# A graph network on one core: a selection of the first softmax moves to ScalarE, and twenty gathers move ahead of the scatters

## The chip, the cores and the metric

The kernel runs on one core of one Trainium2 chip. The time is device microseconds of one execution. The core has five engines that run side by side, each with its own instruction stream: TensorE (PE in the profile, with PEld for its weight loads), VectorE (DVE), ScalarE (ACT), GpSimd (POOL) and SyncE (SP). SyncE only issues DMA transfers here; ScalarE and GpSimd can issue them too. All transfers run on the same 16 DMA engines. The engines wait for each other through semaphores.

## What is computed

Two layers of a graph network on 3125 nodes and 50000 edges, which are sorted by `dst`. The change touches the first layer, an attention with four heads:

```python
z = jnp.einsum('ni,hoi->nho', h, W1)
es = jnp.einsum('nho,ho->nh', z, a_s)
ed = jnp.einsum('nho,ho->nh', z, a_d)
e = _leaky(es[src] + ed[dst])
alpha = _segment_softmax(e, dst, n)
m = jax.ops.segment_sum(alpha[:, :, None] * z[src], dst, num_segments=n)
...
z2 = h1 @ W2.T
e2 = _leaky((z2 @ a2[:OUT_DIM])[src] + (z2 @ a2[OUT_DIM:])[dst])
...
a_in = jax.ops.segment_sum(feat_in[src] * iw[:, None], dst, num_segments=N)
a_out = jax.ops.segment_sum(feat_out[dst] * ow[:, None], src, num_segments=N)
```

After `z2` the first layer repeats the softmax and the sum with one head; the last two lines are the second layer's.

## The kernel before

**Units.** A tile is 125 nodes (25 tiles). A chunk is 128 edges (`EC` = 392 chunks). An item is one chunk as seen from one destination tile (`NI` = 416 items). A group is `G` = 8 items, so the softmax has `NG` = 52 groups.

**Stages on the way to the change.** The edges are loaded and the table `z_tab` of projected nodes is computed and stored. SyncE clears a large array `back` in HBM with 42 stores (`clear_back`, L386), into which GpSimd later scatters the edge weights of the second layer. Meanwhile GpSimd starts to fill a ring of `R` = 52 chunk buffers in SBUF with gathers from `z_tab` (`gather`, L1703): `AHEAD` = 32 of them, in two parts of `TURN` = 16, inside `spread_rows`. Then `firsts_out` (L1324) loads a small index array with four transfers and waits for them. Then GpSimd waits until the clearing has landed and the first cells are known (L1478), and `send_back` issues its first 168 scatters (L1489). After these it issues the remaining gathers: `ring_turn` waits, from chunk 52 on and at every fourth chunk, until the items that still used the ring place have been scaled. GpSimd takes no part in the fences between the stages.

**The first softmax** (`edge_softmax` with layer 1, named es1). Each group needs a row of 1024 local destination numbers and a row of 1024 local source numbers, in bfloat16, each copied to all 128 partitions. SyncE loads both (L732, L733) into one of `WAYS` = 4 buffers. VectorE compares each with the partition's own number (`select_key` L767 gives `sel_l`, `select_other` L774 gives `sel_o`); the result, a matrix of zeros and ones, is what TensorE multiplies with the tables of node terms (`lookups`, L796 three products for each item with `sel_o`, and L799 one with `sel_l`). VectorE masks and sums what comes back (`masked` L749, `mark` L755, `source_term` L761, `own_term` L771, `total` L778). VectorE works in the order masked(n), mark(n+1), source_term(n), select_key(n+2), own_term(n), select_other(n+2), total(n). The counters that tie the engines together: `s_selected` (a selection is made; SyncE waits for it too before it loads over the buffer of four groups earlier), `s_looked` (the lookups of a group are done) and `s_summed` (total is done; the lookups two groups later wait for it, since they share the PSUM banks). ScalarE has nothing to do in these groups.

Behind the 52 groups come scans over the edges on VectorE, a few transposes on TensorE and the exponentials on ScalarE; then the first aggregation (`aggregate_heads`, named ag1) goes through the items with the ring's chunks. Its operations are `make` (L987, L991) and `add_item` (L938) on VectorE, the scaling L968 on ScalarE and the product L1023 on TensorE. The second softmax (es2, one head) uses the same function later on.

Of the kernel before, what the change touches and what calls it, by code (L numbers as in the profile page):

```python
# [139 lines left out]
def build(nc, x, src, dst, edge_weight, edge_weight_n2, W1, a1, W2, a2, gamma, beta,  # L140
          W_in, b_in, W_out, b_out, W_x2i, b_x2i, W_h2h, out):
    ctx = ExitStack()
    with ctx:
        held = []

        def sem(name):
            held.append(nc.alloc_semaphore(name=name))
            return held[-1]
# [62 lines left out]
        part = sb("part", [128, 1])  # L211
        col = sb("col", [128, 128])
# [166 lines left out]
        AHEAD = 2 * TURN  # L379
# [324 lines left out]
        def edge_softmax(block, scope, name, H, layer, scans, unused=None):  # L704
# [20 lines left out]

            @block.sync
            def _(sp):
                sp.sem_inc(s_selected, WAYS)

                def load(n, b, r):  # L730
                    sp.wait_ge(s_selected, n + 1)
                    sp.dma_start(rows_l[:, b, :], rows_of(row_local, n)).then_inc(s_rows[b], 16)  # L732
                    sp.dma_start(rows_o[:, b, :], rows_of(row_other, n)).then_inc(s_rows[b], 16)  # L733

                staggered(sp, NG, ((load, 0),), ways=WAYS)

            @block.vector
            def _(dve):
# [24 lines left out]
                def select_key(n, b, r):  # L763

                    dve.wait_ge(s_rows[b], r * 32 + 32)
                    dve.wait_ge(s_looked, n + 1)
                    v.tensor_scalar(sel_l[:, b % 2, :], rows_l[:, b, :], part[:], None, ALU.is_equal)  # L767
# [5 lines left out]
                def select_other(n, b, r):  # L773
                    v.tensor_scalar(sel_o[:, b % 2, :], rows_o[:, b, :], part[:], None, ALU.is_equal).then_inc(s_selected, 1)  # L774
# [12 lines left out]
            def _(pe):  # L787
                pe.sem_inc(s_looked, 2)

                def lookups(n, b, tiles):  # L790
                    pe.wait_ge(s_selected, n + 1 + WAYS)
                    pe.wait_ge(s_summed, n + 1)
# [806 lines left out]
        def _(dve):  # L1599
# [16 lines left out]
            dve.sem_inc(s_ident, 1)  # L1616
            c(v.tensor_scalar(below[:], col[:], part[:], None, ALU.is_gt))
# [102 lines left out]
        with ExitStack() as inner:  # L1720
# [24 lines left out]
            @block.gpsimd  # L1745
            def _(pool):
                keys(pool)
                fetch(pool)
                cells(pool)
                firsts_sent(pool)  # L1750

                def ahead(part):
                    if part == 0:
                        pool.wait_ge(s_index, 1)
                        pool.wait_ge(flow.s_stored[0], 32)
                    for n in range(part * TURN, (part + 1) * TURN):
                        gather(z_tab, n)

                spread_rows(pool, ahead)
                firsts_out(pool)  # L1760

# [523 lines left out]
```

## Time and profile before

| | us |
|---|---|
| runs | 2404.18, 2406.79, 2406.92 (median 2406.79) |
| profiled execution: its time | 2408.98 |
| profiled execution: its span | 2407.2 |
| PE, DVE, POOL, ACT busy | 1641.8, 1527.5, 1649.8, 420.0 |
| the 52 groups of the first softmax | 178 to 352 |
| the first aggregation starts | 407 |

The profiled execution took 2.2 us more than the median, and 1.8 us of it lie outside the span. No engine is busy all the time: each stage has its own bound. The table of stretches tells for each stage how much of it an engine works, the timeline gives the start of each instruction and, in square brackets, how long its engine had been idle and what ended that, and the table of waits sums these. "issue" means that the engine waited for nothing that the profile shows. DMA issues stand as SPq, ACTq and POOLq.

### The profile page before, as it was taken

To read this page: it belongs to the slowest core of one execution; us is meant where nothing else is said; L and a number is where in the kernel's file an instruction comes from. 1 tells how busy PE (TensorE), PEld (TensorE's weight loads), DVE (VectorE), ACT (ScalarE), POOL (GpSimd) and SP (SyncE) were. 2 spreads that over 40 slices of the span, in tenths; PEclk is the share of its full clock that TensorE was granted. 3 is DMA by queue.
4 is the path that set the end of the run, shared out by engine and by line. 5 is a ranking of instruction groups with operands and counts; after the bars stand their busy time and mean duration, and the time that the engine had idled before them with its cause. 6 is when DMAs were issued, how large, how long until landed. Compare 5 with 4: busy or idle time off the path is not lost. (4 is left out here: it accounts for less than half of the span.)

```text
span 2407.2 us, 43129 instructions
## 1 busy us (share of the span) xinstructions
PE 1641.8 (68%) x8812; PEld 1195.7 (50%) x8813; DVE 1527.5 (63%) x4441; ACT 420.0 (17%) x1748; POOL 1649.8 (69%) x1732
## 2 busy tenths in 40 slices
PE   4557762565656566465665565554699999999985
PEld 3326661343434334354443333333477877878852
DVE  5649987666666667587755555557545555555556
ACT  4200003444444453300000000002100000000013
POOL 3747777677777777777777777777476666666632
PEclk9655555777777777855777777777899999999999
DMA  8998850333333320497333333331555556556533
GB/s 336 322 373 157 161 99 18 92 101 102 101 102 102 100 78 14 113 230 188 106 105 105 105 105 105 105 88 44 157 174 195 192 169 202 178 184 201 167 92 121
DMA packets 135855, 342.50 MB, mean 142 GB/s; under 512 B 39040, under 2 KB 53470, under 8 KB 126897
## 3 DMA queue, kind: packets, MB, share of 16 engines
q1 hardware_dynamic: 60944, 172.61, 23.8%
q0 software_dynamic: 71664, 159.88, 23.0%
q10 hardware_dynamic: 3088, 8.56, 1.3%
q14 instruction: 141, 1.16, 0.2%
q8 instruction: 18, 0.29, 0.0%
HBM read 275.69 MB, written 65.22 MB: 142 GB/s over the span
## 5 line engine op out<-in xcount | busy, mean ns | idle before, releaser
L1703 POOL DMA_INDIRECT ring<-z_tab,chunk_ix x784 | 753.4, 961 | 256.9 <-issue 217.2
L1119 POOL DMA_INDIRECT ag_rowb<-h_tab,ag_ixb x416 | 402.1, 967 | 186.0 <-issue 116.0
L1489 POOL DMA_INDIRECT back<-stage_bw,stage_bp x392 | 403.7, 1030 | 134.5 <-issue 123.8
L1086 PE MATMUL bank<-ring,ag_selb 128*125 x832 | 294.3, 514 | 199.3 <-DMA ring<-z_tab,chunk_ix 101.0
L938 DVE TENSOR_TENSOR acc<-acc,bank 125x261 f32 (+1 forms) x832 | 351.1, 422 | 114.5 <-PE bank L1086 106.5
L1023 PE MATMUL bank<-ag_scl,ag_selb 128*125 128x261 f32 x832 | 278.6, 483 | 197.1 <-DVE acc L938 185.4
L2126 PE MATMUL bank<-hb,block_in 125*125 125x257 f32 (+2 forms) x1400 | 364.6, 382 | 19.1 <-DMA block_in<-back 19.1
L1086 PEld LDWEIGHTS bank<-ring,ag_selb 128*125 128x125 f32 x832 | 199.3, 253 | 294.3 <-issue 256.4
L1181 DVE TENSOR_TENSOR acc<-acc,bank 125x256 f32 x416 | 175.0, 421 | 231.3 <-PE bank L1214 230.6
L1023 PEld LDWEIGHTS bank<-ag_scl,ag_selb 128*125 128x125 f32 x832 | 179.3, 232 | 269.4 <-DVE ag_selb L987 199.4
L2126 PEld LDWEIGHTS bank<-hb,block_in 125*125 125x125 f32 (+2 forms) x1400 | 263.1, 188 | 63.1 <-DMA block_in<-back 19.9
L796 PE MATMUL bank<-s_part,es_shared 125*128 125x100 bf16 (+1 forms) x2496 | 157.5, 234 | 136.3 <-DVE es_e L778 57.9
L1214 PE MATMUL bank<-ag_rowb,ag_selb 128*125 128x256 f32 x832 | 240.2, 381 | 9.1 <-DMA ag_rowb<-h_tab,ag_ixb 8.7
L968 ACT ACTIVATE ag_scl<-ring,w_all 128x64 f32 x832 | 240.3, 336 | 2.6 <-issue 2.6
L987 DVE TENSOR_SCALAR ag_selb<-col,dst_local 128x125 f32<-128x125 f32 x416 | 119.0, 286 | 175.7 <-issue 175.5
L1061 DVE TENSOR_SCALAR ag_selb<-col,dst_local,w_all 128x125 f32<-128x125 f32 x416 | 155.3, 374 | 96.0 <-issue 48.9
L796 PEld LDWEIGHTS bank<-s_part,es_shared 125*128 125x128 bf16 x2496 | 140.4, 124 | 146.3 <-issue 80.1
L1214 PEld LDWEIGHTS bank<-ag_rowb,ag_selb 128*125 128x125 f32 x832 | 154.2, 188 | 76.8 <-issue 50.7
L1169 DVE TENSOR_SCALAR ag_selb<-col,dst_local,dst_weight 128x125 f32<-128x125 f32 x416 | 148.4, 357 | 35.3 <-PE bank L1214 34.7
L966 ACT ACTIVATE ag_scl<-w_all 128x5 f32 (+1 forms) x416 | 82.3, 198 | 264.0 <-PE bank L1023 248.9
L991 DVE TENSOR_TENSOR ag_scl<-ring,w_all 128x128 f32 (+1 forms) x416 | 118.5, 285 | 1.7 <-issue 0.5
L1394 PE MATMUL bank<-key_part,ident_h 98*128 98x512 f16 x198 | 88.3, 551 | 19.1 <-SPq L181 9.9
(329 smaller groups left out, 1688.9 us busy)
## 6 DMA issues: line engine op xcount, KB each, us to landing
block_in<-back SPq DMA_DIRECT2D x25, 1750.0 KB, 9.9
back<-w_all SPq DMA_DIRECT2D x42, 1024.0 KB
es_shared<-row_local SPq DMA_DIRECT2D x104, 256.0 KB
es_shared<-row_other SPq DMA_DIRECT2D x104, 256.0 KB
ring<-z_tab,chunk_ix POOLq DMA_INDIRECT x784, 2.8
ag_rowb<-h_tab,ag_ixb POOLq DMA_INDIRECT x416, 4.3
back<-stage_bw,stage_bp POOLq DMA_INDIRECT x392
gate_tab<-base_res SPq DMA_DIRECT2D x25, 250.0 KB
```

Of the source, the lines that this page charges most:

```text
L796: nc.tensor.matmul(o, sel_o[0:TN, b, k * CH:(k + 1) * CH], s_part[:, m, 0:H * NT], start=(m == 0), stop=(m == 2))
L938: nc.vector.tensor_tensor(o, o, bank[k % 4][0:TN, 0:W], ALU.add).then_inc(s_added, 1)
L968: last = nc.scalar.activation(scaled[:, k % SEL, h * HID:(h + 1) * HID], ring_flat[:, bass.ds(at + h * HID, HID)], ACT.Copy, scale=w_all[: ...
L1023: nc.tensor.matmul(bank[k % 4][0:TN, 0:WA], sel[:, k % SEL, :], scaled[:, k % SEL, :], start=True, stop=True).then_inc(s_product, 1)
L1061: nc.vector.tensor_scalar(sel[:, k % SEL, :], col[:, 0:TN], it_d["local"][:, bass.ds(n, 1)], w_all[:, bass.ds(n, 1)], ALU.is_equal, ALU.mu ...
L1086: nc.tensor.matmul(bank[k % 4][0:TN, 0:W], sel[:, k % SEL, :], ring_flat[:, bass.ds(at, W)], start=True, stop=True).then_inc(s_product, 1)
L1119: nc.gpsimd.indirect_dma_start(rows[:, k % RB, 0:D], None, table, bass.IndirectOffsetOnAxis(ap=ix[:, k:k + 1], axis=0)).then_inc(s_rows[k ...
L1181: nc.vector.tensor_tensor(o, o, bank[k % BANKS][0:TN, 0:W], ALU.add).then_inc(s_added, 1)
L1214: nc.tensor.matmul(bank[k % BANKS][0:TN, 0:W], sel[:, k % RING, :], rows[:, k, 0:W], start=True, stop=True).then_inc(s_product, 1)
L1489: nc.gpsimd.indirect_dma_start(back, bass.IndirectOffsetOnAxis(ap=stage_bp[:, h, k:k + 1], axis=0), stage_bw[:, h, k:k + 1], None).then_in ...
L1703: nc.gpsimd.indirect_dma_start(ring[:, n % R, 0:D], None, table, bass.IndirectOffsetOnAxis(ap=chunk_ix[:, n:n + 1], axis=0)).then_inc(s_ro ...
L2126: last = nc.tensor.matmul(bank[4][0:TN, 0:HW], block_in[0:high, b, t * TN:(t + 1) * TN], hb[0:high, t * HW:(t + 1) * HW], start=first, sto ...
```

## The change

Three things are done.

1. In the first softmax only (`near`), `select_other` leaves VectorE. ScalarE makes `sel_o` with two activations: `distance` computes the square of (number minus the partition's own number), and `select_near` computes relu(1 minus that square). ScalarE goes through distance(n+1), select_near(n). `lookups` gets a wait for `s_near`. VectorE's `select_key` now raises `s_selected`.
2. The row pairs of groups 0 to 3 are issued on ScalarE's queue. SyncE issues the pairs from group 4 on, and waits for `s_looked` instead of `s_selected`: pair n is loaded once the lookups of group n-4 are done. A constant `minus` is computed once at the start of the kernel.
3. `AHEAD` goes from 32 to 52. The twenty new gathers stand behind `firsts_out`, ahead of the wait for the clearing and of the scatters.

```diff
         part = sb("part", [128, 1])
+        minus = sb("minus", [128, 1])
...
-        AHEAD = 2 * TURN
+        AHEAD = R
...
+            near = layer == 1
+            if near:
+                s_square, s_near = sem(name + "_square"), sem(name + "_near")
+                square = sb(name + "_square", [128, 2, G * CH], BF16, scope)
+
+                @block.scalar
+                def _(act):
+                    for n in range(WAYS):
+                        nc.scalar.dma_start(rows_l[:, n, :], rows_of(row_local, n)).then_inc(s_rows[n], 16)
+                        nc.scalar.dma_start(rows_o[:, n, :], rows_of(row_other, n)).then_inc(s_rows[n], 16)
+
+                    def distance(n, b, r):
+                        act.wait_ge(s_rows[b], r * 32 + 32)
+                        if not isinstance(n, int) or n >= 2:
+                            act.wait_ge(s_near, n - 1)
+                        nc.scalar.activation(square[:, b % 2, :], rows_o[:, b, :], ACT.Square, bias=minus[:]).then_inc(s_square, 1)
+
+                    def select_near(n, b, r):
+                        act.wait_ge(s_square, n + 1)
+                        act.wait_ge(s_looked, n + 1)
+                        nc.scalar.activation(sel_o[:, b % 2, :], square[:, b % 2, :], ACT.Relu, bias=ones[:, 0:1], scale=-1.0).then_inc(s_near, 1)
+
+                    staggered(act, NG, ((distance, 1), (select_near, 0)), ways=WAYS)
...
                 def load(n, b, r):
-                    sp.wait_ge(s_selected, n + 1)
+                    if near:
+                        sp.wait_ge(s_looked, n - (WAYS - 3))
+                    else:
+                        sp.wait_ge(s_selected, n + 1)
...
-                staggered(sp, NG, ((load, 0),), ways=WAYS)
+                if near:
+                    for n in range(WAYS, 2 * WAYS):
+                        load(n, n % WAYS, n // WAYS)
+                    with sp.Fori(2, NG // WAYS) as i:
+                        for b in range(WAYS):
+                            load(i * WAYS + b, b, i)
+                else:
+                    staggered(sp, NG, ((load, 0),), ways=WAYS)
...
                 def select_other(n, b, r):
-                    v.tensor_scalar(sel_o[:, b % 2, :], rows_o[:, b, :], part[:], None, ALU.is_equal).then_inc(s_selected, 1)
+                    if not near:
+                        v.tensor_scalar(sel_o[:, b % 2, :], rows_o[:, b, :], part[:], None, ALU.is_equal).then_inc(s_selected, 1)
...
                     pe.wait_ge(s_selected, n + 1 + WAYS)
+                    if near:
+                        pe.wait_ge(s_near, n + 1)
...
+            c(v.tensor_scalar(minus[:], part[:], -1.0, None, ALU.mult))
...
-                    for n in range(part * TURN, (part + 1) * TURN):
+                    for n in range(part * TURN, AHEAD if part == 2 else (part + 1) * TURN):
                         gather(z_tab, n)
 
                 spread_rows(pool, ahead)
                 firsts_out(pool)
+                ahead(2)
```

(`s_looked` begins at 2 and gets one for each group of lookups, so that its value n-1 means that the lookups of group n-4 are done.)

In three places the order of the instructions moves. First SyncE in the first softmax, the loop over the loads. Before, every load waits for `es1_sel`, the counter of selections:

```order
L732 ISA [waits es1_sel]
L732 DMA es1_shared<-row_local 128x1024
L733 DMA es1_shared<-row_other 128x1024
L731 REGISTER_ALU
L732 ISA [waits es1_sel]
L732 DMA es1_shared<-row_local 128x1024
```

The same loop after, with the line numbers of the changed kernel:

```order
L760 ISA [waits es1_look]
L760 DMA es1_shared<-row_local 128x1024
L761 DMA es1_shared<-row_other 128x1024
L760 ISA [waits es1_look]
L760 DMA es1_shared<-row_local 128x1024
```

The wait is now for the lookups (`es1_look` is `s_looked`).

Then ScalarE, from the last loads that it issues into its loop. Before, ScalarE has no instruction in these groups. After (`es1_row0` to `es1_row3` are the counters of landed rows, `es1_square` is `s_square`, `es1_near` is `s_near`):

```order
L736 DMA es1_shared<-row_other 128x1024
L742 ACTIVATE es1_square<-es1_shared,minus 128x1024 [waits es1_row0]
L86 UNCONDITIONAL_BRANCH
L86 ISA
L741 REGISTER_ALU [waits es1_row1]
L742 ACTIVATE es1_square<-es1_shared,minus 128x1024 [waits es1_near]
L745 REGISTER_ALU
L747 ACTIVATE es1_shared<-es1_square,ones 128x1024 [waits es1_look,es1_square]
L742 ACTIVATE es1_square<-es1_shared,minus 128x1024 [waits es1_near,es1_row2]
L745 REGISTER_ALU
L747 ACTIVATE es1_shared<-es1_square,ones 128x1024 [waits es1_look,es1_square]
```

The activation that waits for the rows of the next group stands ahead of the selection of this group.

Last GpSimd between the second part of the early gathers and the scatters. Before:

```order
L1703 DMA ring<-z_tab,chunk_ix 128x256 x16
L1324 DMA first_i<-first_tab 128x1 [waits bk_fi,id_ed]
L1324 DMA first_i<-first_tab 128x1 x2
L1324 DMA first_i<-first_tab 8x1
L1762 UNCONDITIONAL_BRANCH [waits bk_fi]
L1478 UNCONDITIONAL_BRANCH [waits cells,back_zero]
```

After:

```order
L1744 DMA ring<-z_tab,chunk_ix 128x256 x16
L1364 DMA first_i<-first_tab 128x1 [waits bk_fi,id_ed]
L1364 DMA first_i<-first_tab 128x1 x2
L1364 DMA first_i<-first_tab 8x1
L1744 DMA ring<-z_tab,chunk_ix 128x256 [waits bk_fi]
L1744 DMA ring<-z_tab,chunk_ix 128x256 x19
L1804 UNCONDITIONAL_BRANCH
L1518 UNCONDITIONAL_BRANCH [waits cells,back_zero]
```

The twenty gathers stand behind the wait for the four small loads (`bk_fi`) and ahead of the wait for the clearing (`back_zero`).

## Rows read from the trace of the kernel before

**Rows 1.** Busy time by stretch: us, then each engine, PEclk, DMA share, GB/s

```profile
158.00:178.00 20.00, 0.00 (x0) 0.00 (x0) 0.46 (x2) 0.00 (x0) 0.63 (x3) 0.50 0.95 384
178.00:352.00 174.00, 123.54 (x1664) 119.01 (x1664) 169.98 (x416) 0.00 (x0) 128.84 (x139) 0.50 0.77 147
```

**Rows 2.** Timeline of VectorE and TensorE, first and last groups: start us, us, instruction

```profile
181.09 1.06 DVE L749 TENSOR_TENSOR es_prod<-bank,es_hot 128x400 f32<-128x400 f32 x2 [1.36 <-PE bank L799]
...
346.08 0.24 DVE L771 TENSOR_REDUCE es_ed<-bank 128x32 f32<-128x96 f32 x1
346.25 0.47 DVE L774 TENSOR_SCALAR es_shared<-es_shared,part 128x1024 bf16<-128x1024 bf16 x1
346.64 0.20 DVE L778 TENSOR_TENSOR es_e<-es_es,es_ed 128x32 f32<-128x32 f32 x1
...
346.89 2.18 PE L796 MATMUL bank<-s_part,es_shared 125*128 125x100 bf16 x24 [0.65 <-DVE es_e L778]
...
348.87 0.40 PE L799 MATMUL bank<-d_part,es_shared 125*128 x8
348.90 0.24 DVE L771 TENSOR_REDUCE es_ed<-bank 128x32 f32<-128x96 f32 x1
349.17 0.21 DVE L778 TENSOR_TENSOR es_e<-es_es,es_ed 128x32 f32<-128x32 f32 x1
...
349.31 1.05 DVE L749 TENSOR_TENSOR es_prod<-bank,es_hot 128x400 f32<-128x400 f32 x2
```

**Rows 3.** Timeline of the second softmax, SyncE and VectorE, its first group

```profile
1006.10 0.40 SPq L732 DMA_DIRECT2D es_shared<-row_local  x1
...
1011.47 0.57 DVE L767 TENSOR_SCALAR es_shared<-es_shared,part 128x1024 bf16<-128x1024 bf16 x1 [6.18 <-DMA es_shared<-row_other]
1011.96 0.47 DVE L774 TENSOR_SCALAR es_shared<-es_shared,part 128x1024 bf16<-128x1024 bf16 x1
...
1012.60 0.33 SPq L732 DMA_DIRECT2D es_shared<-row_local  x1
```

**Rows 4.** Timeline of SyncE, the last pair of loads of the first softmax

```profile
333.91 0.33 SPq L732 DMA_DIRECT2D es_shared<-row_local  x1
```

**Rows 5.** Busy time in two half microseconds behind it, columns as in rows 1

```profile
338.50:339.00 0.50, 0.50 (x9) 0.50 (x8) 0.50 (x1) 0.00 (x0) 0.24 (x1) 0.50 0.27 79
339.00:339.50 0.50, 0.50 (x11) 0.50 (x9) 0.50 (x2) 0.00 (x0) 0.45 (x1) 0.50 0.05 1
```

**Rows 6.** Groups of ScalarE by shape: count | busy, mean ns | idle before

```profile
L670 ACT ACTIVATE pr_res<-bank 125x256 f32<-125x256 f32 x25 | 9.6, 384 | 22.3 <-DMA z_tab<-pr_res 20.4 <-PE bank L611 1.8
...
L1985 ACT ACTIVATE hb<-hb 125x1024 f32<-125x1024 f32 x5 | 5.3, 1057 | 3.8 <-DVEq L1959 3.8
...
L1982 ACT ACTIVATE hb<-x_sb,shift,rstd 125x256 f32<-125x256 f32 x5 | 2.9, 589 | 0.7 <-DVEq L564 0.7
```

**Rows 7.** Timeline of all engines, the start of the first softmax

```profile
147.58 2.26 POOL L1324 DMA_DIRECT2D first_i<-first_tab  x4
...
158.72 0.36 SPq L732 DMA_DIRECT2D es_shared<-row_local  x1
...
176.48 0.20 POOL L1484 COPY stage_bp<-back_at 128x28 int32<-128x28 int32 x1 [26.63 <-DMA back<-w_all]
...
177.54 0.48 DVE L767 TENSOR_SCALAR es_shared<-es_shared,part 128x1024 bf16<-128x1024 bf16 x1 [20.07 <-DMA es_shared<-row_other]
```

**Rows 8.** DMA issues between 60 and 178 us: count, KB, median us to landing

```profile
first_i<-first_tab POOLq DMA_DIRECT2D x1, 0.0 KB, 17.3
```

**Rows 9.** Timeline of GpSimd and VectorE where the first aggregation starts

```profile
406.93 0.29 DVE L987 TENSOR_SCALAR ag_selb<-col,dst_local 128x125 f32<-128x125 f32 x1 [1.51 <-issue]
...
408.59 0.97 POOL L1489 DMA_INDIRECT back<-stage_bw,stage_bp  x1 [0.30 <-issue]
409.87 1.00 POOL L1703 DMA_INDIRECT ring<-z_tab,chunk_ix  x1 [0.30 <-issue]
...
437.91 0.94 POOL L1703 DMA_INDIRECT ring<-z_tab,chunk_ix  x1 [2.51 <-DVE ag_scl L991]
```

**Rows 10.** Waits between 405 and 880 us: total, times, longest

```profile
POOL ring L1703 <- DVE ag_scl L991: 27.5, 34, 4.2
```

More of the change, by code:

```diff
@@ L766, in select_key @@
                     dve.wait_ge(s_looked, n + 1)
-                    v.tensor_scalar(sel_l[:, b % 2, :], rows_l[:, b, :], part[:], None, ALU.is_equal)
+                    last = v.tensor_scalar(sel_l[:, b % 2, :], rows_l[:, b, :], part[:], None, ALU.is_equal)
+                    if near:
+                        last.then_inc(s_selected, 1)
                 def own_term(n, b, r):
@@ L791, in lookups @@
                     pe.wait_ge(s_selected, n + 1 + WAYS)
+                    if near:
+                        pe.wait_ge(s_near, n + 1)
                     pe.wait_ge(s_summed, n + 1)
```

## The prediction

> **What bounds the kernel now.** I read the table of stretches first. In the 174 us of the 52 groups VectorE works 169.98 us and TensorE 123.54 us [rows 1], ScalarE nothing: VectorE sets the pace. The timeline of the groups shows it. The first `masked` starts at 181.09, the last at 349.31 [rows 2], so a group takes 168.22 / 51 = 3.30 us. In front of these groups lies a wait: the first row pair is issued at 158.72 and used at 177.54, after 20.07 us of idle VectorE [rows 7], in a stretch where DMA is 95% busy with the clearing [rows 1]. Then I looked at who needs GpSimd. Its scatters end at 409.87, it issues the twenty gathers of chunks 32 to 51, and stands until 437.91 for a ring place that VectorE frees [rows 9]; over the first aggregation it waits 27.5 us for VectorE in this way [rows 10]. So that stage goes at VectorE's pace, not at the gathers', and starts when the softmax and its scans are done. Whatever the 52 groups gain or lose reaches the end of the kernel.
>
> **The selection that leaves VectorE.** `select_other` is 0.47 us for a group, but neighbours overlap. With it, `own_term` at 346.08 is followed by `total` at 346.64, 0.56 us; without it, in the last group, 348.90 to 349.17, 0.27 us [rows 2]. That is 0.29 us at least, and 0.39 us at most (346.25 to 346.64, the step from its start to the next). VectorE alone would then need 2.91 to 3.01 us for a group, 15 to 20 us less over 52 groups. What is late next? TensorE's lookups take 346.89 to 349.27 (348.87 plus 0.40), 2.38 us [rows 2], below that.
>
> **What ScalarE needs.** No row shows this activation. The nearest: 1024 columns without a pointer operand 1057 ns; 256 columns 384 ns with none and 589 ns with two pointers (scale and bias), so about 0.10 us for each pointer [rows 6]. The new ones have one pointer: 1.16 us each, two for a group, 2.32 us. Alone that fits below 3.0 us. The bounds are 1.06 (no pointer cost) and 1.26 us (two).
> The Trainium skill (ScalarE: Activation LUTs, "Rules for kernel authors") speaks against the move: relu, add and the like belong on VectorE, which it calls up to about 3 times faster for bfloat16. The trace agrees in kind, 0.47 us against 1.06 us for 1024 columns [rows 2, 6]. Its figure for an activation with a pointer bias ("What ACT_TABLE_LOAD costs": about 280 ns and 0.833 ns a column) gives 1.13 us as an estimate; the loop below would be 10.62 instead of 10.68 us.
>
> **The new wait, which I take to decide.** SyncE now loads pair n when the lookups of group n-4 are done, two steps later in the chain than before, when the selections of n-4 were enough. And ScalarE works in the order distance(n), select_near(n-1): the first of these waits for pair n, and what is queued behind it is the selection of group n-1, for which TensorE's lookups of n-1 wait. This closes a loop from the end of the lookups of n-4 to the end of the lookups of n-1, three groups:
> SyncE wakes and issues, 0.17 us (`select_other` ends at 1011.96 + 0.47, the next issue starts at 1012.60) [rows 3]; the pair lands; ScalarE wakes 0.1, squares 1.16, wakes 0.07, selects 1.16; TensorE wakes 0.05 (as from 346.64 + 0.20 to 346.89) and looks up, 2.38 [rows 2]. ScalarE's wakings are estimates from TensorE's 0.05 and from the 0.17.
> The landing: in the second softmax the first pair is issued at 1006.10 and VectorE, which stood for it, starts at 1011.47: 5.37 us [rows 3]. In the first softmax the last pair is issued at 333.91 [rows 4]; the DMA share falls to 0.27 up to 339.0 and to 0.05 up to 339.5 [rows 5], so it landed around 339.5: 5.1 to 5.6 us. I take 5.6, the value of this stage, where scatters and rows share the DMA. Loads that overlap their neighbours, as all but the last do, may be somewhat slower: up to 6.4 us as the upper bound, 0.8 above.
> Sum: 0.17 + 5.6 + 0.1 + 1.16 + 0.07 + 1.16 + 0.05 + 2.38 = 10.69 us for three groups, 3.56 us for one. That is longer than VectorE's 3.0 us and also than today's 3.30. Before, no such loop binds: a pair was issued four groups after the selection, with no PE or ACT in between.
> Some 46 of the 52 groups run in this state (the first four have their rows early, the last two wait for no pair): 46 x (3.56 - 3.30) = +12 us. With 5.1 us for the landing and 1.06 for the activations the loop is 9.99, 3.33 a group, +1 us; with 5.37, +9 us; with 6.4, 11.49, 3.83 a group, +24 us.
>
> **The first rows.** On ScalarE's queue they don't stand behind the clearing's stores any more. Pair 0 can land between 158.72 + 5.4 = 164 (an idle DMA) and 177.5 (no gain). But select_near(0) stands behind distance(1), so group 0 needs pair 1 too, and the three queues share a DMA that is 95% full. And SyncE's pair 4 still stands behind the clearing, which now ends later: the rows (2.1 MB) and the gathers that fall into it (about 10 of 0.13 MB) cost 3.4 MB / 384 GB/s = 9 us [rows 1]. So groups 0 to 3 start earlier and the rest hits the old end of the clearing, 176.48 [rows 7], moved out by up to 9. I set this part to 0, from -5 to +5.
> The Trainium skill (DMA: Bandwidth & Descriptors, "Queues, rings and completion order") has each DMA engine take turns between its queues packet by packet. By that the first pairs do pass the clearing, and the clearing pays for them; no row of before shows rows on a queue of their own.
>
> **The gathers.** They don't start at 149.8, when the four small loads are issued, but when these have landed: the last took 17.3 us [rows 8], about 149.3 + 17.3 = 166.6. Twenty gathers at 1.26 us (409.87 to 437.91 less the wait of 2.51 and 0.3, over 20) [rows 9] end at about 192. So only 10 us of the 26.63 us of idle time [rows 7] are left to cover them, and the scatters begin at 192 instead of 176.48, and end at 425 instead of 409.87. Who waits? The next gather, chunk 52, may not go before VectorE has scaled 28 items, 31.0 us behind the first (406.93 to 437.91) [rows 9]: at 437.91 today, at about 450 if the softmax ends 12 us later. 425 is well ahead, and the gathers gain nothing either, since the wait at the ring takes their place. Cost 0; if the groups ended 15 us earlier, the ring place would come free at 423 and GpSimd be 2 us late, while chunk 52 is only needed 24 items later. 0 again.
> `minus` is one small VectorE operation in front of a wait for the edges: 0 to 0.3 us, taken as 0.
>
> **Sum.** +12 us on the profiled 2408.98, thus 2421; on the median, 2.2 us lower, 2406.8 + 12 = 2419.
>
> **Rivals.**
> *VectorE's share is gained* (faster). The loop doesn't bind, because the pair lands in under 4 us, or because the two activations are much shorter in bfloat16. Then the groups run at 2.96 us: 52 x 0.34 = 18 us less, 2389. It decides below a loop of 3 x 2.96 = 8.9 us, thus a landing below 3.8 us. Against it: both landings that can be read are over 5 us. For it: both stand for one pair each. 0.13.
> *A draw.* The loop comes out near 3 x 3.30 = 9.9 us, which a landing of 4.8 us would give, or the start wins its 5 us. 2402 to 2411. 0.17.
> *The loop, as summed.* 2412 to 2431. 0.65.
> *The loop and the clearing.* The row landings slow down under the later clearing and scatters, as by the upper bounds: 24 + 5, 2436. 0.05.
> *The early gathers don't do what they say*: holds in all four cases, price 0.
>
> **Chances.** What a measurement of this kernel can tell from no change is about 0.2%, 5 us. Faster by more: 0.14; within: 0.16; slower by more: 0.70. The range leaves out the fast case and the last one: 2402 to 2432.
>
> **What would show it.** In the table of stretches of the changed kernel VectorE should have idle time in the groups, about 0.5 us a group, and `masked` or `select_key` wait for TensorE. The spacing of `masked` should be 3.56 us. The waits of TensorE L796 should name the activation of `sel_o`, and those of the first activation the rows. ScalarE should be busy about 120 us. GpSimd's gathers should run from 167 to 192. The forecast is wrong if the spacing is below 3.3 us; then either the landing is shorter than 5 us or the activations take less than 1.06 us.

## The result and the profile after

The changed kernel takes 2417.32 us (median of 5, 2416.75 to 2421.09) against 2406.79 us, ratio 1.0039, 95% interval 1.0028 to 1.0050. In a second set of runs it took 2414.13 us (11 runs) against 2408.08 us, ratio 1.0027 (1.0018 to 1.0036). It is slower by 6 to 10.5 us. The profiled execution took 2416.75 us; its span is 2415.0 us, 7.8 us above that of before.

Line numbers of the changed kernel are higher, by 28 for SyncE's loads and by 35 to 41 for the rest: the masked products are L784, `select_key` L802, `own_term` L808, `total` L816, the lookups L836 and L839, SyncE's loads L760 and L761, ScalarE's distance L742 and its selection L747, the ring's gathers L1744, the sends L1529.

The stretch of the groups, from the table of stretches (columns as in rows 1):

```profile
178.00:352.00 174.00, 111.16 (x1580) 107.18 (x1579) 146.84 (x341) 108.16 (x99) 129.49 (x142) 0.57 0.77 159
```

VectorE, 169.98 us busy before [rows 1], now stands idle for 27 of 174 us, and ScalarE works 108 us. The waits between 160 and 362 us name a chain (in total, times, longest):

```profile
ACT es_square L742 <- DMA es_shared<-row_other: 162.4, 46, 90.9
...
PE bank L836 <- ACT es_shared L747: 82.0, 39, 28.1
...
DVE es_prod L784 <- PE bank L839: 23.2, 33, 4.4
```

ScalarE's distance waits for rows, TensorE for ScalarE's selection, VectorE for TensorE. (The longest waits of ScalarE and TensorE, 90.9 and 28.1 us, are those for the stage to begin.) The first masked product starts at 179.91 (181.09 before, [rows 2]), the last at 359.13 (349.31 before): the mean spacing is 179.22 / 51 = 3.51 us, and the groups end 9.8 us later.

One round of the loop, from the timeline of SyncE, ScalarE and TensorE:

```profile
302.24 0.33 SPq L760 DMA_DIRECT2D es_shared<-row_local  x1
...
302.66 0.38 SPq L761 DMA_DIRECT2D es_shared<-row_other  x1
...
308.03 1.15 ACT L742 ACTIVATE es_square<-es_shared,minus 128x1024 bf16<-128x1024 bf16 x1 [1.61 <-DMA es_shared<-row_other]
...
309.09 1.13 ACT L747 ACTIVATE es_shared<-es_square,ones 128x1024 bf16<-128x1024 bf16 x1
...
310.28 2.18 PE L836 MATMUL bank<-s_part,es_shared 125*128 125x100 bf16 x24 [1.42 <-ACT es_shared L747]
...
312.26 0.40 PE L839 MATMUL bank<-d_part,es_shared 125*128 x8
312.83 0.33 SPq L760 DMA_DIRECT2D es_shared<-row_local  x1
```

From issue to issue: 5.79 us until the distance starts on the landed pair, 1.06 to the selection, 1.19 to the lookups, 2.38 for these, 0.17 to the next issue, together 10.59 us. In between two other pairs were loaded, so this is a round of three groups, 3.53 us each.

Before the groups:

```profile
168.38 1.15 ACT L742 ACTIVATE es_square<-es_shared,minus 128x1024 bf16<-128x1024 bf16 x1 [90.85 <-DMA es_shared<-row_other]
168.38 0.49 DVE L802 TENSOR_SCALAR es_shared<-es_shared,part 128x1024 bf16<-128x1024 bf16 x1 [11.48 <-DMA es_shared<-row_other]
168.38 1.03 POOL L1744 DMA_INDIRECT ring<-z_tab,chunk_ix  x1 [18.02 <-DMA first_i<-first_tab]
...
175.13 1.15 ACT L742 ACTIVATE es_square<-es_shared,minus 128x1024 bf16<-128x1024 bf16 x1 [5.61 <-DMA es_shared<-row_other]
...
176.19 1.13 ACT L747 ACTIVATE es_shared<-es_square,ones 128x1024 bf16<-128x1024 bf16 x1
...
186.52 0.57 DVE L784 TENSOR_TENSOR es_prod<-bank,es_hot 128x400 f32<-128x400 f32 x1 [3.46 <-PE bank L839]
```

The first pair is there at 168.38, 9 us earlier than in [rows 7]. The selection of group 0 nevertheless waits for pair 1, 6.75 us more, as it stands behind the distance of group 1, and the second masked product comes 6.61 us after the first. All but 1.2 us of the head start is gone by the first product, and the second product is late. That the place behind the distance costs the first product its lead is shown by the kernel below with ScalarE's order swapped, where it starts at 175.45 for 179.91.

GpSimd (the last gather of the twenty, the copy ahead of the first send, the last send, the next gather):

```profile
192.46 0.98 POOL L1744 DMA_INDIRECT ring<-z_tab,chunk_ix  x1 [0.30 <-issue]
193.45 0.21 POOL L1524 COPY stage_bp<-back_at 128x28 int32<-128x28 int32 x1
...
422.35 1.10 POOL L1529 DMA_INDIRECT back<-stage_bw,stage_bp  x1 [0.30 <-issue]
448.48 0.99 POOL L1744 DMA_INDIRECT ring<-z_tab,chunk_ix  x1 [25.02 <-ACT ag_scl L1008]
```

The wait for the clearing (26.63 us in [rows 7]) is gone, and a wait of 25.02 us for a ring place stands at 448.48 instead (437.91 in [rows 9]). Then the delay of the groups travels through the kernel: the first scaling of a ring chunk on VectorE, with which the sums of the first aggregation begin, starts 9.9 us later (417.07 for 407.13), the last gather of the first layer 11.2 us (898.39 for 887.22), that of the second 10.4 us (1622.4 for 1612.0). What follows came out 2.6 us shorter in this execution, which leaves the 7.8 us of the span. That much is not a finding: in the fourteen profiles of this document the part behind the last sum of the second layer takes from 762.9 to 768.1 us.

### The profile page after: what moved, and what is told of

It is laid out like the page before. It is cut to its first block and busy times, and to the rows that moved or that the text cites. A ratio compares the mean times of both kernels' runs of the same rounds, so it can differ in the third digit from the quotient of the medians.

```text
span 2415.0 us, 43374 instructions
## 1 busy us (share of the span) xinstructions
PE 1638.8 (68%) x8812; PEld 1191.8 (49%) x8813; DVE 1509.2 (62%) x4390; ACT 535.0 (22%) x1852; POOL 1646.6 (68%) x1732
## 3 DMA queue, kind: packets, MB, share of 16 engines
q14 instruction: 142, 1.16, 0.2%
## 5 line engine op out<-in xcount | busy, mean ns | idle before, releaser
L1744 POOL DMA_INDIRECT ring<-z_tab,chunk_ix x784 | 752.8, 960 | 297.9 <-issue 218.4
L1529 POOL DMA_INDIRECT back<-stage_bw,stage_bp x392 | 403.9, 1030 | 132.0 <-issue 120.4
L836 PE MATMUL bank<-s_part,es_shared 125*128 125x100 bf16 (+1 forms) x2496 | 151.7, 229 | 150.7 <-ACT es_shared L747 82.0
L836 PEld LDWEIGHTS bank<-s_part,es_shared 125*128 125x128 bf16 x2496 | 135.4, 121 | 160.4 <-ACT es_shared L747 85.6
```

What stands on the lines that cost most here:

```text
L836: nc.tensor.matmul(o, sel_o[0:TN, b, k * CH:(k + 1) * CH], s_part[:, m, 0:H * NT], start=(m == 0), stop=(m == 2))
L1529: nc.gpsimd.indirect_dma_start(back, bass.IndirectOffsetOnAxis(ap=stage_bp[:, h, k:k + 1], axis=0), stage_bw[:, h, k:k + 1], None).then_in ...
L1744: nc.gpsimd.indirect_dma_start(ring[:, n % R, 0:D], None, table, bass.IndirectOffsetOnAxis(ap=chunk_ix[:, n:n + 1], axis=0)).then_inc(s_ro ...
```

## The experiments

**Theory.** The loop load, distance, selection, lookups sets the pace of the groups; it exists because the load waits for the lookups and because the selection of a group stands behind the next group's distance. **Rivals.** ScalarE's work as such, or the late load alone; the first rows or the gathers. The four kernels of this section's first part ran on one chip, where the kernel before took 2408.18 us (30 runs).

**Earlier loads.**

```diff
-                    if near:
-                        sp.wait_ge(s_looked, n - (WAYS - 3))
-                    else:
-                        sp.wait_ge(s_selected, n + 1)
+                    sp.wait_ge(s_selected, n + 1)
                     sp.dma_start(rows_l[:, b, :], rows_of(row_local, n)).then_inc(s_rows[b], 16)
+                    if near:
+                        sp.wait_ge(s_square, n - (WAYS - 1))
```

> The changed kernel, but a row pair is loaded as soon as its buffer has been read: the local row waits for the selection on VectorE, the other row for the square on ScalarE, four groups earlier. The order distance(n+1), select_near(n) stays. Theory (the loop of load, landing, square, selection and lookups sets the pace): the landing has four groups of time and leaves the loop, VectorE sets the pace, spacing of the groups 2.9 to 3.0 us instead of 3.51, the groups end 25 us earlier, about 2391 us, 16 us below the kernel before. Rival (ScalarE or the DMA can't keep up at that pace, or the selections on two engines cost by themselves): spacing stays above 3.3 us, 2407 us or more.

Measured: 2403.54 us, ratio 0.9982 (0.9972 to 0.9992), spacing 3.23 us, masked products from 180.37 to 345.20. The loop is gone: between 200 and 330 us TensorE waits for VectorE's `total` and no longer for ScalarE's selection.

```profile
ACT es_square L742 <- DMA es_shared<-row_other: 42.3, 41, 1.6
...
PE bank L835 <- DVE es_e L815: 37.8, 40, 1.8
```

(ScalarE still waits for rows, but nobody waits for ScalarE by it.) VectorE's step, however, did not fall to 2.9 us, and the time is 12.5 us above the expected 2391.

**ScalarE's order.**

```diff
-                    staggered(act, NG, ((distance, 1), (select_near, 0)), ways=WAYS)
+                    staggered(act, NG, ((select_near, 0), (distance, 1)), ways=WAYS)
```

> The changed kernel, but ScalarE goes through select_near(n), distance(n+1) instead of distance(n+1), select_near(n); the loads still wait for the lookups. Theory: the loop now closes over four groups (load n behind the lookups of n-4, then distance n, select n, lookups n), 10.6 / 4 = 2.65 us, below VectorE's 3.0: spacing 2.9 to 3.0 us, about 2391 us. Rival (the late load alone is the harm, the order doesn't matter): spacing 3.5 us, 2417 us.

Measured: 2402.19 us, ratio 0.9976 (0.9963 to 0.9988), spacing 3.26 us. Two neighbouring steps swapped, with every load as late as in the changed kernel, take 12 to 15 us off it. So the late load does no harm alone; both parts of the loop are needed. (They ran in different sets, but the ratios to the kernel before of each set give the same 12 to 15 us.) The waits between 200 and 330 us of this kernel:

```profile
PE bank L836 <- DVE es_e L816: 37.2, 39, 1.8
...
DVE es_prod L784 <- issue: 3.5, 9, 0.4
```

TensorE now waits for VectorE's `total` and VectorE for nothing of theirs. Most spacings are 3.09 to 3.11 us, and nearly every fourth, at the turn of the program's loop, is 3.51 or more (in the kernel before the shortest are 3.21 and those at the turn 3.5). Expected were 2.9 to 3.0: a second question, taken up below.

**The gathers alone**, put on the kernel before.

```diff
-        AHEAD = 2 * TURN
+        AHEAD = R
...
                 firsts_out(pool)
+                ahead(2)
```

> The kernel before, with the twenty gathers ahead of the scatters and nothing else. Theory: GpSimd waits at the ring instead, no change, 2405 to 2409 us; gathers from 167 to 192, scatters end 15 us later. Rival (the gathers slow the clearing and the first rows): the first group starts up to 5 us later and the time is 2410 to 2413.

Measured: 2409.70 us, ratio 1.0006 (0.9997 to 1.0015), spacing 3.30. No change that can be told. The sends ended at 423, as expected; the groups started 1.5 us later.

**The first rows' queue alone**, put on the kernel before. (SyncE's loads then begin with group 4, as in the change.)

```diff
+            if layer == 1:
+                @block.scalar
+                def _(act):
+                    for n in range(WAYS):
+                        nc.scalar.dma_start(rows_l[:, n, :], rows_of(row_local, n)).then_inc(s_rows[n], 16)
+                        nc.scalar.dma_start(rows_o[:, n, :], rows_of(row_other, n)).then_inc(s_rows[n], 16)
...
```

> The kernel before, with the row pairs of groups 0 to 3 on ScalarE's queue and nothing else. Theory: the first lookups start about 3 us earlier, the pairs from group 4 on still stand behind the clearing, which ends later: between -3 and +1 us, 2404 to 2408. Rival (the first rows are worth their whole wait): 10 us or more less, under 2397.

Measured: 2404.55 us, ratio 0.9985 (0.9976 to 0.9994). The first masked product starts at 175.77, 5.3 us earlier, where group 0 needs no second pair; 3 us were expected. This part gains 3.6 us on its own, and the changed kernel spends most of it at the distance of group 1.

**A dose in the loop and off it.** The next four ran beside 18 runs of the kernel before, 2408.06 us. An additional activation of 512 columns in each group, once in the changed kernel, once in the one with ScalarE's order swapped. (`extra` is a tile that nobody reads, `s_extra` its counter.)

```diff
                         nc.scalar.activation(square[:, b % 2, :], rows_o[:, b, :], ACT.Square, bias=minus[:]).then_inc(s_square, 1)
+                        if not isinstance(n, int) or n >= 2:
+                            act.wait_ge(s_extra, n - 1)
+                        nc.scalar.activation(extra[:, b % 2, :], rows_o[:, b, 0:512], ACT.Square, bias=minus[:]).then_inc(s_extra, 1)
```

> The changed kernel with one more activation in every group on ScalarE: the square of 512 of the 1024 columns, written to a tile that nobody reads, between the distance of one group and the selection of the group before. Between the rows of ScalarE's forms (384 ns for 256 columns of the mean, 1148 ns for 1024 columns) it should take 0.6 to 0.7 us. Theory (a loop of rows, two activations and lookups paces the groups, once round for three groups): each round is 0.6 to 0.7 us longer, so the spacing of the first masked products goes from 3.51 to 3.71 to 3.75 us, and over some 49 groups the time from 2417 to 2427 to 2429 us. Rival (VectorE, or TensorE, paces the groups and ScalarE only seems late): ScalarE has 1.2 us of slack in each group, nothing moves, 2416 to 2418 us.

> The same additional activation of 512 columns in every group, but in the kernel whose ScalarE makes the selection of a group before the distance of the next (which took 2402.2 us). Theory: there ScalarE's work stands off the loop, its 2.28 us a group and the 0.65 us added are 2.93 us of a spacing of 3.26 us, so nothing moves: 2401 to 2404 us, spacing 3.26. Rival (ScalarE's work as such costs the groups, by its sum or by what it takes from the others' memory): +0.2 us a group as in the kernel with the other order, 2411 to 2413 us.

Measured: 2426.03 us in the loop, ratio 1.0073 (1.0061 to 1.0086), 9 to 12 us above the changed kernel; 2401.03 us off it, ratio 0.9973 (0.9963 to 0.9983), 1 us below the kernel without it, which is no difference. The dose in the loop, from the timeline of ScalarE, with the selection that follows it:

```profile
304.89 0.70 ACT L746 ACTIVATE es_extra<-es_shared,minus 128x512 bf16<-128x512 bf16 x1
305.50 1.13 ACT L751 ACTIVATE es_shared<-es_square,ones 128x1024 bf16<-128x1024 bf16 x1
```

The dose off the loop, from the row of its tile (ns min/median/max, first and last start):

```profile
L746 ACT ACTIVATE es_extra<-es_shared,minus x52: 704/706/709, 168.5 to 335.2; 128x512 bf16<-128x512 bf16 x52
```

In the loop it holds the selection up by 0.61 us, a third of which is 0.20. The spacing is 3.66 us, where 3.71 to 3.75 were expected. Behind the second group the mean is 3.61 us, 0.16 to 0.19 above the two profiles of the changed kernel (3.45 and 3.43), so one dose costs nearly once for three groups. Off the loop the spacing is 3.26, unchanged. ScalarE has time to spare; what costs is what stands in the loop. With the earlier loads and the swap of the order this settles the cause.

**The cover of a wait.** Why did VectorE's step fall only from 3.21 to 3.09 us? In [rows 2] `own_term` and `total` stand 0.56 us apart with the selection between them and 0.27 us without. Inside the program's loop it looks different. VectorE's timeline in the kernel before:

```profile
253.61 0.24 DVE L771 TENSOR_REDUCE es_ed<-bank 128x32 f32<-128x96 f32 x1
253.78 0.47 DVE L774 TENSOR_SCALAR es_shared<-es_shared,part 128x1024 bf16<-128x1024 bf16 x1
254.17 0.20 DVE L778 TENSOR_TENSOR es_e<-es_es,es_ed 128x32 f32 x1
254.29 1.04 DVE L749 TENSOR_TENSOR es_prod<-bank,es_hot 128x400 f32<-128x400 f32 x2
```

and in the kernel with ScalarE's order swapped:

```profile
252.88 0.25 DVE L808 TENSOR_REDUCE es_ed<-bank 128x32 f32<-128x96 f32 x1
253.26 0.21 DVE L816 TENSOR_TENSOR es_e<-es_es,es_ed 128x32 f32 x1
253.44 1.06 DVE L784 TENSOR_TENSOR es_prod<-bank,es_hot 128x400 f32<-128x400 f32 x2
```

`total` waits until `own_term` has finished. Before, the selection filled that wait: 0.17 + 0.39 + 0.12 = 0.68 us from `own_term` to the next product. Without it 0.38 + 0.18 = 0.56. The selection gave back 0.12 us, not its 0.39. If that is the reason, another independent step in its place must bring the rest. The edit, on the kernel with ScalarE's order swapped:

```diff
-                staggered(dve, NG, ((masked, 0), (mark, 1), (source_term, 0), (select_key, 2), (own_term, 0), (select_other, 2),
+                staggered(dve, NG, ((masked, 0), (mark, 1), (source_term, 0), (own_term, 0), (select_key, 2), (select_other, 2),
```

> ScalarE's selection before the next distance, and on VectorE the own terms' sum moved ahead of the selection of keys, so that the total, which waits for the own terms, has the selection of keys between them and itself. In the kernel without this move the own terms start 0.38 us before the total (0.28 us where no loop's registers are counted on) though the operation shows 0.25 us, and the total's start to the next products is 0.18 us; VectorE's step is 3.09 us. Theory (the selection that left VectorE had covered the wait of the total for the own terms, and so gave back only 0.12 us of its 0.39 us): with the cover put back by the selection of keys the step falls to 2.92 to 2.98 us, over 49 groups 5 to 8 us, time 2394 to 2397 us. Rival (the step of 3.09 us comes from ScalarE's reads and writes beside VectorE, which hold each of its operations up): step 3.09 us, time 2401 to 2403 us.

Measured: 2391.34 us, ratio 0.9929 (0.9913 to 0.9946), better than the expected 2394 to 2397, with the step at 2.82 us in most groups:

```profile
255.43 0.25 DVE L808 TENSOR_REDUCE es_ed<-bank 128x32 f32<-128x96 f32 x1
255.60 0.48 DVE L802 TENSOR_SCALAR es_shared<-es_shared,part 128x1024 bf16<-128x1024 bf16 x1
255.99 0.22 DVE L816 TENSOR_TENSOR es_e<-es_es,es_ed 128x32 f32 x1
256.12 0.57 DVE L784 TENSOR_TENSOR es_prod<-bank,es_hot 128x400 f32<-128x400 f32 x1
```

0.69 us from `own_term` to the product again, now with the selection of keys in it: 3.21 - 0.39 = 2.82, the full share. That ScalarE's reads and writes would hold VectorE up, the rival, is refuted: nothing of it shows in this step.

**The changed kernel without the twenty gathers.**

```diff
-        AHEAD = R
+        AHEAD = 2 * TURN
...
-                ahead(2)
```

> The changed kernel with 32 chunks gathered ahead, as before the change, so without the twenty gathers during the clearing. Theory (the gathers neither gain at the first sums nor cost at the start): 2415.5 to 2418.5 us, no change that can be told. Rival (the twenty gathers take the lines of the first rows and hold the groups' start up by 1 to 4 us, which the gathers put on the kernel before could not show since its rows came later, on another queue): 2413 to 2416 us, with the first masked product 1 to 4 us earlier. Rival on the other side (the chunks gathered early are wanted at the first sums): 2419 to 2422 us.

Measured: 2415.18 us, ratio 1.0029 (1.0018 to 1.0040), the same as the changed kernel's second set within the intervals. Its second masked product does come 3.48 us after the first instead of 6.61 (6.88 in the second profile of the changed kernel); the groups ended 3.1 us earlier than there, and the times do not show it: in the profile the part behind the second layer's last sum is 3.9 us longer than there, within the spread named above.

The last four ran on one chip with 15 runs of the kernel before, 2408.08 us.

**The same taken out of the fastest kernel.** The edit is that of the diff above, on the kernel of 2391.34 us (ScalarE's order swapped, own terms first on VectorE).

> Selection before the next distance on ScalarE, the own terms ahead of the selection of keys on VectorE (the kernel of 2391.3 us), and without the twenty gathers during the clearing. Theory (the gathers share the lines with the rows of the first groups: with them the second masked product of the changed kernel came 6.61 us after the first, without them 3.48 us): in the kernel of 2391.3 us the first four spacings are 8.23, 4.22, 3.91 and 3.59 us where three rows of 2.82 and one of 3.3 us would stand, so they shrink by 3 to 5 us, 2386 to 2389 us. Rival (the first rows come late by the clearing and the copies of the stage, whatever GpSimd gathers): 2390.5 to 2392.5 us.

Measured: 2395.11 us, ratio 0.9942 (0.9929 to 0.9956). The start came as the theory said, the first four spacings being 4.68, 4.28, 2.83 and 3.15 us, and the groups ended 3.5 us earlier (328.0 for 331.5). But the time rose by 4 us, which neither the theory nor the rival had. GpSimd's rows tell why (the last send, the next gather, the last gather of the first layer). Without the gathers:

```profile
411.87 1.16 POOL L1529 DMA_INDIRECT back<-stage_bw,stage_bp  x1 [0.30 <-issue]
413.34 1.00 POOL L1744 DMA_INDIRECT ring<-z_tab,chunk_ix  x1 [0.31 <-issue]
...
877.24 0.95 POOL L1744 DMA_INDIRECT ring<-z_tab,chunk_ix  x1 [0.30 <-issue]
878.20 0.21 POOL L1524 COPY stage_bp<-back_at 128x28 int32<-128x28 int32 x1
```

With them:

```profile
424.50 0.96 POOL L1529 DMA_INDIRECT back<-stage_bw,stage_bp  x1 [0.30 <-issue]
425.77 0.98 POOL L1744 DMA_INDIRECT ring<-z_tab,chunk_ix  x1 [0.30 <-issue]
...
871.03 0.98 POOL L1744 DMA_INDIRECT ring<-z_tab,chunk_ix  x1 [0.30 <-issue]
```

Without them 360 gathers take 463.9 us from 413.34 on, 1.29 us each, and GpSimd never waits for a ring place beyond the 0.3 us that lie between any two: it is the bound. With them 340 are left, and although these start 12.4 us later they end 6.2 us earlier. Who is the bound shows in the time from the first scaling of a ring chunk to the last gather. It is 480.1 us in the kernel before (407.1 to 887.22), where GpSimd waits for ring places [rows 10], and 481.5 us in the kernel of 2391 us (389.5 to 871.03), where it waits as well (between 405 and 880 us):

```profile
POOL ring L1744 <- DVE ag_scl L1031: 18.3, 25, 1.4
```

In both the sums are the bound. In the kernel without the gathers it is 491.2 us (386.0 to 877.24). So the gathers keep the sums the bound when these start 18 to 21 us earlier than before; at the old start the 360 gathers did that too, and the twenty save nothing. What GpSimd loses stays lost: in all fourteen profiles the last sum of the second layer starts 518.5 to 521.5 us after GpSimd's first gather of that layer, be that at 1107 or at 1138, wherever the second softmax ended. By the medians the twenty gathers are worth about 4 us in this kernel, by the spans of the two profiles (2391.3 and 2393.3) 2 us. The intervals of the two ratios overlap, but medians, profiles and GpSimd's rows point the same way.

**Early loads on top of that.**

The edit of the first experiment, on the kernel of 2395.11 us.

> The same kernel without gathers, and with each load of rows sent as soon as its own selection has read the slot (the other end's after its distance, the local after the selection of keys), and no longer after the lookups. Theory (at VectorE's step of 2.82 us the loop is out of the way: ScalarE waits for rows, 26 us over 130 us, but VectorE waits for TensorE only 2.9 us): no difference from the kernel without early loads beyond 2 us. Rival (the loads, 5.6 us after the lookups, are again what spoils single spacings of 2.9 to 3.3 us): 3 to 6 us faster than it.

Measured: 2399.32 us, ratio 0.9961 (0.9948 to 0.9975), 4 us slower than without them, against both expectations. The groups' end and the first sum come within 0.3 us of the same times (327.8 and 385.7 us); GpSimd's sends in front of the gathers take longer, from 178.91 to 415.61 us (178.19 to 411.87), 3.0 us more, so its gathers start 3.6 us later and all behind it with them. Why loads sent earlier slow the sends is not settled.

**VectorE's order in the changed kernel.** The edit is the one line of the cover, on the changed kernel; beside it ran the changed kernel unedited.

> The changed kernel with the own terms ahead of the selection of keys on VectorE as its only edit; ScalarE's order and the loads stay. Theory (the loop of load, distance, selection and lookups sets the mean, and VectorE's step of 3.09 us shows only where the loop is early): the step of VectorE falls to 2.82 us and its wait for TensorE grows; the sum of three spacings stays 10.4 to 10.6 us, the time 2414 to 2418 us. Rival (VectorE's step counts in this kernel too, by 0.27 us a group): 2403 to 2406 us.

> The changed kernel unedited, on the chip of the other three, so that edits to it are compared in one job: 2415 to 2419 us. Against it the kernel without the twenty gathers, 2415.2 us in its own job, would be 2 us faster if the first rows do come earlier without them, and equal otherwise.

Measured: 2419.20 us, ratio 1.0041 (1.0027 to 1.0055), beside 2414.13 us for the changed kernel unedited (a little below the expected 2415). The spacing is 3.50 us with the edit and 3.49 without. The waits between 200 and 330 us, with the edit:

```profile
DVE es_prod L784 <- PE bank L839: 19.6, 30, 2.0
```

and without it, in the same set:

```profile
DVE es_prod L784 <- PE bank L839: 10.8, 22, 0.9
```

(In the first profile of the changed kernel it is 12.6 us.) As the theory has it, VectorE is done earlier and waits longer. The 5 us that this kernel is slower by were not expected; they put it above the 2414 to 2418 of the theory, and 13 us above the rival. Of the 8.3 us between the spans of the two profiles 2.4 us lie in the second layer's 168 sends: these take 230.2 to 230.9 us in the four kernels with this order, which the second softmax shares, and 226.5 to 229.1 us in the others. The rest is not settled.

## Why the prediction came out as it did

**What bounds the kernel: right for this change.** The groups' end, later by 9.8 us, reached the last gather of the second layer as +10.4 us. That whatever the groups gain or lose reaches the end is not so in general: without the twenty gathers the fastest kernel's groups ended 3.5 us earlier and its time was 4 us longer.

**The loop: right, and its size nearly.** Summed were 10.69 us; the round above is 10.59, and the mean of the 47 rounds in the timeline 10.47. The landing with its wakings and issue was 0.17 + 5.6 + 0.1 = 5.87 and measured 0.17 + 5.79 = 5.96. The activations run 1.15 and 1.13 us (taken 1.16), but the second starts 1.06 us after the first: neighbours overlap on ScalarE as on VectorE, which I had used for the one and not for the other. One term was missing and others were too large. Missing: once in four groups, where TensorE's program loop turns, its lookups start 1.6 to 2.4 us after the selection instead of 1.19, as here 2.21 us after the selection at 311.58:

```profile
313.79 2.16 PE L836 MATMUL bank<-s_part,es_shared 125*128 125x100 bf16 x24 [1.13 <-issue]
```

That is +0.25 us in the mean of the rounds. Too large: the distance's step, 1.16 + 0.07 for 1.05, the lookups, 2.38 for 2.25, the landing with its waking, 5.7 for 5.62, and the issue, 0.17 for 0.11. (With 1.13 us for each activation the prediction's loop comes to 10.63 instead of 10.69 us, where it has 10.62 instead of 10.68.) Where the Trainium skill (ScalarE: Activation LUTs, "What ACT_TABLE_LOAD costs") gives 1.13 us for such an activation, the rows have 1.13 and 1.15. The rule of the Trainium skill (the same page, "Rules for kernel authors") that relu, add and the like belong on VectorE agrees with the rows in the price of one operation (0.47 us there), yet did not decide: 2.28 us of ScalarE a group cost nothing off the loop.

**The multiplication by 46: too large.** This is the term that was mis-sized, by 4 us; not the number of groups was too large but the excess for each, 0.26 us for 0.15. The 50 spacings behind the second group's average (179.22 - 6.61) / 50 = 3.45 us against 3.30, which is +7.6 us, not +12. A part of the difference is TensorE's clock: it was granted 0.57 of full speed in this stretch and 0.50, the level of 1.2 GHz, before, and where it is high the round is shorter. Two lookups three microseconds apart:

```profile
265.32 1.27 PE L836 MATMUL bank<-s_part,es_shared 125*128 125x100 bf16 x24 [1.95 <-ACT es_shared L747]
...
268.61 2.18 PE L836 MATMUL bank<-s_part,es_shared 125*128 125x100 bf16 x24 [1.81 <-ACT es_shared L747]
```

The term used 2.18 us for all of them, which is the 0.13 us a round in the list above. The start made up for it: taken as 0 within -5 to +5, it was -1.2 for the first product and +3.4 for the second, +2 in all, so two errors cancelled, which is luck. The forecast of 2419 is thus nearer to 2417.3 than its terms are to theirs; against the second set, 2414.1, it is 5 us too high, about the excess in the loop's term.

**VectorE alone, 2.91 to 3.01 us: wrong, without effect on the time.** The 0.29 us called the least that the selection gives back came from the last group, which stands behind the program's loop. Inside it the gain was 0.12 us. (Behind the loop the figure holds: the last spacings with ScalarE's order swapped are 2.94 to 2.95 us.) An operation that fills another's wait is worth less than its step when it leaves. The faster rival was priced at 2389 us by this error: with the loop gone and nothing else the kernels take 2402 to 2404 us. That 2391 us was reached in the end needed the cover put back.

**The first rows: the steps were right.** Pair 0 landed in between, at 168.4; the selection of group 0 waited for pair 1; alone, on the kernel before, the part gained 3.6 us. That rows on their own queue pass the clearing agrees with the Trainium skill (DMA: Bandwidth & Descriptors, "Queues, rings and completion order"), by which each DMA engine takes turns between its queues; the trace has the pair in 11 us from its issue (157.3 to 168.38) where it had 18.8 (158.72 to 177.54).

**The gathers: right for this kernel.** 168.4 to 192.5 was foreseen as 167 to 192, the sends' end at 422 as 425, the wait at 448.5 as about 450, cost 0. The remark that the cost stays 0 if the groups ended 15 us earlier holds for 18 us earlier (481.5 us against 480.1 above). What it missed is the other side: at that pace the twenty gathers gain something, 2 to 4 us, since without them GpSimd becomes the bound. (One reading was off, without effect: the scatters of the kernel before end at 409.56; 409.87 is the start of the next gather.)

## What to carry to other kernels

When a step is moved to another engine, draw the loop it closes with the waits of the buffers, and look at what stands behind its wait in that engine's order: swapping two neighbouring steps turned +6 to +10.5 us into -6. Before counting a removed operation's step as gained, ask whose wait it filled, in rows from inside the loop and not from its unrolled ends. And a part that gains nothing now can be worth something when the bound has moved, so try it again after the others.

## What the runs showed of the hardware

TensorE's granted clock in the groups rose where the groups were paced otherwise. Between 200 and 330 us it was 0.50 in the kernel before and with the dose in the loop, 0.55 in the changed kernel (0.51 without the twenty gathers), 0.54 to 0.58 in the kernels of 2401 to 2403.5 us, 0.66 in the one of 2391.3 us, 0.59 in that without the gathers and 0.71 with the early loads on top. I had held it at 0.50. At the higher level the 24 lookups of a group take 1.27 us for 2.18. The time does not follow the clock: 0.71 went with 2399 us and 0.66 with 2391 us.

GpSimd's sends take longer with another order of VectorE's operations beside them: in the second softmax from send to send (gaps of over 3 us left out) 1.345 to 1.368 us in the four kernels with the keys' selection behind the own terms, 1.319 to 1.339 us in the others. What of VectorE's order does that was not tried.

A step that waits for the one before it on VectorE starts 0.38 us behind it inside the program's loop; an independent step starts 0.17 us behind. The turn of a program's loop shows too: 0.3 to 0.4 us on VectorE at every fourth group, and 1.1 us in which TensorE waits for nothing that the profile shows.
